# Order of ScalarE and VectorE work in the first three steps of the first attention

**Profile.** The page is one execution under the profiler, slowest core; times in us unless marked ns, Lnnn a source line. Parts: engine busy times, 40 slices in busy tenths (PEclk is TensorE's granted clock), DMA queues, the critical chain, the costliest instruction groups (busy, mean ns, idle before and its releaser), DMA issues. The chain is left out here.

```text
span 1803.3 us, 31943 instructions
## 1 busy us (share of the span) xinstructions
PE 1700.8 (94%) x12512; PEld 887.9 (49%) x12512; DVE 1235.8 (69%) x2352; ACT 718.5 (40%) x1295; POOL 484.6 (27%) x371
## 2 busy tenths in 40 slices
PE   5889999999999999999999999998899999999998
PEld 2444555555555555554555444444444444444443
DVE  5776666565656556566556577686888888888873
ACT  5443333333333333332334322334444445454442
POOL 0142560803507117057100000000023332232334
PEclk9899999999999999999999999999999999999999
DMA  6122251421403214126220311012534544344340
GB/s 240 36 59 71 57 167 21 133 59 53 136 13 110 79 25 164 25 66 184 68 83 13 135 24 24 1 24 82 173 62 90 85 77 90 71 82 88 67 86 18
DMA packets 231213, 141.52 MB, mean 78 GB/s; under 512 B 215072, under 2 KB 215328, under 8 KB 223136
## 3 DMA queue, kind: packets, MB, share of 16 engines
q1 hardware_dynamic: 163488, 122.77, 25.0%
q10 hardware_dynamic: 67584, 16.79, 5.5%
HBM read 65.60 MB, written 20.97 MB: 48 GB/s over the span
## 5 line engine op out<-in xcount | busy, mean ns | idle before, releaser
L763 PE MATMUL bank<-R 128*128 128x512 f16 (+1 forms) x7152 | 1300.3, 341 | 28.1 <-DVE R L1651 8.8
L763 PEld LDWEIGHTS bank<-R 128*128 128x128 f16 x7152 | 584.7, 98 | 680.9 <-issue 35.6
L1651 DVE SCALAR_TENSOR_TENSOR R<-bank,biases,R 128x512 f16<-128x512 f32 x288 | 204.7, 746 | 224.3 <-ACT R L1229 181.4
L625 POOL TENSOR_TENSOR R<-R 128x512 f32<-128x512 f32 x112 | 144.7, 1292 | 344.1 <-ACT R L1437 342.8
L1229 ACT ACTIVATE R<-bank,biases 128x512 f16<-128x512 f32 x128 | 87.6, 686 | 261.7 <-PE bank L763 252.1
L512 POOL TENSOR_SCALAR R<-R 128x2048 f32<-128x2048 f32 (+1 forms) x20 | 33.0, 1651 | 415.8 <-PE bank L763 351.5
L1437 ACT ACTIVATE R<-R,msk 128x512 f32<-128x512 f32 x128 | 90.5, 718 | 114.3 <-DVE R L2002 114.2
L763 PE MATMUL bank<-CT,R 128*128 128x512 f16 x384 | 95.1, 401 | 23.0 <-DVE CT L1625 11.8
L1663 DVE SCALAR_TENSOR_TENSOR R<-bank,R 64x512 f16<-64x512 f32 x64 | 44.0, 688 | 98.7 <-ACT R L1237 98.3
L1736 DVE SCALAR_TENSOR_TENSOR X<-bank,X 128x512 f32<-128x512 f32 x128 | 86.8, 683 | 32.2 <-PE bank L763 32.1
L1237 ACT ACTIVATE R<-bank 64x512 f16<-64x512 f32 x128 | 75.6, 591 | 54.1 <-PE bank L763 52.9
(11 more groups left out here) (160 smaller groups left out, 1649.2 us busy)
## 6 DMA issues: line engine op xcount, KB each, us to landing
R<-in_wB SPq DMA_DIRECT2D x16, 1024.0 KB, 5.6
R<-in_wX SPq DMA_DIRECT2D x16, 1024.0 KB, 4.8
w_split<-AW SPq DMA_DIRECT2D x16, 1024.0 KB, 4.8
R<-w_split SPq DMA_DIRECT2D x12, 1024.0 KB, 6.7
R<-in_ctxT SPq DMA_DIRECT2D x4, 1024.0 KB, 10.0
X<-in_x SPq DMA_DIRECT2D x4, 1024.0 KB, 13.5
out<-X SPq DMA_DIRECT2D x16, 256.0 KB, 2.0
R<-in_wB SPq DMA_DIRECT2D x7, 512.0 KB, 5.6
```

Of the source, the lines that this page charges most:

```text
L625: g.tensor_tensor(acc, acc, tmp[:, e % 2, :], ALU.add).then_inc(e_acc, 1)
L763: last = pe.matmul(dst, a(sa), b(sb_), start=(k == 0), stop=(k == m - 1))
L1651: v.scalar_tensor_tensor(out=dst, in0=src, scalar=bias, in1=hi, op0=ALU.add, op1=ALU.subtract).then_inc(done, 1)
```

**Timings so far.**

| | before |
|---|---|
| median of three runs | 1801.63 us |
| profiled execution | 1805.07 us, span 1803.3 us |
| TensorE matmuls busy | 1700.8 us (94%) |
| VectorE busy | 1235.8 us (69%) |
| ScalarE busy | 718.5 us (40%) |
| GpSimd busy | 484.6 us (27%) |
| mean granted TensorE clock | 0.985 |

**Task.**

```python
x = x + _L0_xattn_ref(_layernorm(x), ctx_4096, Wq, bq, Wkv, bkv, Wo, bo)
x = x + _L0_ffn_ref(_layernorm(x), ...)
x = x + _L1_xattn_ref(_layernorm(x), ctx_4096, ...)
x = x + _L1_ffn_ref(_layernorm(x), ...)

# _L0_xattn_ref
q = (query @ Wq + bq).reshape(B, L, NKV, G, HDIM)
k_, v_ = jnp.split(kv @ Wkv + bkv, 2, axis=-1)
scores = jnp.einsum('blkgd,bmkd->bkglm', q, k) * scale
attn = jax.nn.softmax(scores, axis=-1)
o = jnp.einsum('bkglm,bmkd->blkgd', attn, v).reshape(B, L, NHEAD * HDIM)
return o @ Wo + bo
```

**Modification.** In steps 0 to 2 ScalarE issues the two transposes after the context's high part and after projection 2, and no longer ahead of both. In steps 0 and 1 VectorE writes the low part of projection 2 ahead of the statistics, and no longer behind them. No operation is added or left out.

```diff
@@ ScalarE, b_step
                 phi(1)
                 if early:
                     proj(1)
-                    turn(0)
-                    turn(1)
                     act.wait_ge(raw_in[s % 2], (32, 16, 48)[s])
                     sc.activation(CT[:, s + 1, 0].rearrange("p k n -> p (k n)"), raw[:, s % 2, :], ACT.Copy).then_inc(ctx_hi, 1)
                 else:
@@
                     turn(1)
                     proj(1)
                 proj(2)
+                if early:
+                    turn(0)
+                    turn(1)
                 if norm is not None:
                     chunk_root(act, norm // TC)
                 proj(3)
@@ VectorE, b_step
                     dve.wait_ge(ctx_hi, s + 2)
                     v.tensor_tensor(CT[:, s + 1, 1].rearrange("p k n -> p (k n)"), raw[:, s % 2, :],
                                     CT[:, s + 1, 0].rearrange("p k n -> p (k n)"), ALU.subtract).then_inc(ctx_lo, 1)
-                stats()
-                if not (isinstance(s, int) and s < NC - 1):
-                    proj(1)
-                proj(2)
+                if isinstance(s, int) and s < 2:
+                    proj(2)
+                    stats()
+                else:
+                    stats()
+                    if not (isinstance(s, int) and s < NC - 1):
+                        proj(1)
+                    proj(2)
                 proj(3)
```

**Outcome.** The edit hardly moved the run time (-0.22%).

With the change the kernel takes 1796.38 us (median of 22 runs, 1792.86 to 1803.76); the kernel before, run beside it, takes 1802.01 us (22 runs, 1796.38 to 1805.67). The ratio is 0.9978 with a 95% interval of 0.9968 to 0.9988: about 4 us, 0.22%, faster. The single runs of each kernel scatter by 9 to 11 us, more than twice the gain, so single traces are read here stage by stage and not by their span.

What follows compares the result with a forecast made beforehand. TensorE, busy for 94% of the span, was taken as the bound. Gains of 1.3 (step 1), 1.6 (step 0) and 0.2 us (step 2) sum to 3.1, less about 0.6 for the low clock: 2.5 us won, 1799.1 us, range 1795.8 to 1802.0.

Steps and rivals of the forecast that it cites:

- the first wait: TensorE's 5.45 us idle ahead of step 1's key projection; the change was to start that projection 3.2 us earlier, not all kept.
- step 0: 1.6 us: Forecast gain of about 1.6 us in step 0: step 1's pattern with a little slack before its second wait.
- step 1 wins 1.3 us: Forecast gain in step 1, set by VectorE's chain, which ends TensorE's wait ahead of the second half of value weighting.
- the chain moves by only 1.3 us: Step 1, VectorE's statistics to output parts: start 2.1 us earlier, but projection 2 (0.74 us) stands ahead, leaving 1.3.
- the low clock: TensorE restarting at the low clock after the wait that is left; about 0.6 us taken off the summed 3.1.
- this way, with 7.8 us lost: Low clock doubling second weighting and value projection in two steps, time about 1806 us; slower by over 0.2% given 0.07.
- step 2 wins 0.2 us: Forecast gain in step 2, which has no statistics and where the wait is 0.23 us.
- a delay of the chain, 0.74 us a step: VectorE's projection 2 standing ahead of the statistics, counted as 0.74 us against their 2.1 us earlier start.

**Why the prediction was right, and where its steps were not.**

**The main cause.** The gain is ScalarE's: converting the context ahead of issuing the transposes starts VectorE's low part, its statistics and everything behind them 2 us earlier. With ScalarE's new order alone, in steps 0 to 2, the kernel took 1795.17 us, ratio 0.9963 (0.9948 to 0.9977). With VectorE's new order alone, projection 2 ahead of the statistics in steps 0 and 1, it took 1805.38 us, ratio 1.0023 (1.0009 to 1.0037). The two halves work against each other, and the full change, 0.9978 (0.9968 to 0.9988), keeps what is left.

**The time.** 1799.1 us was forecast with a range of 1795.8 to 1802.0; 1796.38 was measured. A gain of 2.5 us was forecast and the ratio says about 4. Faster by over 0.2% had been given a chance of 0.28; the measured 0.22% lies just beyond that edge, and its interval, 0.12 to 0.32%, on both sides of it. In the one trace after the change the three steps became 2.6 us shorter. That this is so near the 2.5 is luck: steps 1 and 2 were forecast to win 1.3 and 0.2 us, and they lost 1.8 and won 3.2.

**Right: the first wait does not bring its 3.2 us.** The forecast said that the key projection would start 3.2 us earlier and that TensorE would then wait for VectorE's chain (statistics, Newton steps, normalisation, output parts) ahead of the second half of the value weighting. In step 1 the key projection began 16.3 us after the scores, 4.9 us earlier than the 21.2 before. The wait ahead of the second weighting went from none to 4.10 us in step 0 and from 1.43 to 8.23 in step 1.

**Near, in step 0: 1.6 us.** It won 1.2. The second weighting began 2.5 us earlier, and slower matmuls behind it took back 1.3.

**Wrong: step 1 wins 1.3 us.** It lost 1.8. Two terms failed. The first is "the chain moves by only 1.3 us", which took VectorE's durations as fixed. The Newton steps did begin 1.55 us earlier in the step, but one of them now began 0.15 us after GpSimd had begun to convert weights (105.49 against 105.34), and took 1.78 us in place of 0.17. The normalisation of two tiles took 3.40 us; it had met GpSimd in the kernel before too, with 4.09 us. Together they cost 0.9 us more than before, and the second weighting began only 0.65 us earlier in the step. A later normalisation that met GpSimd (1.87 us in place of 0.55) goes with another 0.4 us at the end of the step. The second term that failed, the larger one with 2.1 us, is the low clock, told below. With the load that starts GpSimd's conversions held back until the statistics were done, the same operations took 0.17 and 1.00 us and step 1 was 6.6 us shorter. Going by its 4.09 us, the kernel before could have won a part of that as well; it was not run with the hold.

That such a Newton step takes so long only beside GpSimd is shown by this hold. The slow step ended with GpSimd's operation, at 107.27 and 107.24 us, and so did the two slow ones with VectorE's new order alone, at 111.24 and 113.34 us against 111.23 and 113.32. The Trainium skill, SBUF — State Buffer, section "SBUF: two separate sides", states that VectorE, in a 2-port mode or with two inputs from SBUF, and GpSimd share one pair of ports, that the first to start holds it for its whole instruction, and that the other waits for all of it. The traces agree: the Newton steps lost 1.5 to 1.7 us, and one of GpSimd's conversions takes 1.90.

**Wrong in size: the low clock.** 0.6 us were taken off for TensorE restarting at its lower clock, for both steps. The second weighting took 1.86 us in both (1.04 in step 0 and 1.25 in step 1 before) and the value projection 3.51 and 4.71 us (2.84 in both before). From the start of the second weighting to the start of the next projection this made 1.3 us more in step 0 and 2.1 in step 1, 3.4 together. The forecast had named this way, with 7.8 us lost, and given it few chances; somewhat under half of it came. The granted clock was 0.72 of full speed between 69 and 75 us with the full change, and 1.00 in the same window with ScalarE's new order alone, where TensorE had stood still and restarted ahead of the key projection instead. So the place of a wait matters. Ahead of the key projection, with ScalarE's new order alone, the low clock cost little in step 0: the output part that the second weighting needs was written by about 69.0 us, and the weighting began at 69.61, behind the slow key projection. An estimate from these rows and from the 0.14 us between such a write and the weighting is 0.4 to 0.5 us.

The Trainium skill, TensorE: Matmul & The Clock Gate, "Part 1: The HAM clock gate (the "warmup" mystery)", has two levels, 1.2 and 2.4 GHz, with the lower as the state after idling. The traces agree: 12 matmuls of 512 columns took 5.30 us after the long wait and 2.75 us behind busy stretches.

**Wrong: step 2 wins 0.2 us.** It won 3.2. The forecast took TensorE's wait of 3.1 us ahead of projection 3 as given, since the change doesn't touch what it waits for. But VectorE's low parts of the probabilities, which stood ahead of it, had taken 3.42 us beside GpSimd's additions of a bias. After the change they took 1.46 us. The wait became 1.6 us shorter, and behind it the projection took 2.76 us in place of 4.45, so about half of the 3.2 us is TensorE's clock.

Two things parted the low parts from GpSimd. GpSimd's work starts when the context's low part frees a buffer, so it moved ahead: its last addition of the bias ended at 139.63 instead of 143.57. And VectorE reached the low parts 1.1 us later, at 140.10, because step 1 had grown. With ScalarE's new order alone GpSimd ended as early, at 139.02, but VectorE came to the low parts at 136.15, they took 3.43 us, and step 2 won only 0.3 us. So the win of step 2 came in part out of the loss of step 1; the two together took 65.3 us, 66.0 with ScalarE's new order alone and 66.8 before. With the load held back the low parts took 3.43 us and step 2 took 24.09 us, as before the change (24.08). ScalarE's new order in step 2 alone gave 0.45 us of the 3.2. It is needed, though, to keep the rest: with VectorE's new order alone the low parts were as quick (1.48 us), but the key projection then waited 2.54 us for VectorE, and step 2 took 24.20 us.

**Not said by the forecast: that half of the change costs time.** Its sum counted VectorE's reordering only as a delay of the chain, 0.74 us a step, and counted nothing for the key projection's earlier start. So by its own sum ScalarE's new order alone was the better change, and the forecast did not draw this. VectorE's new order alone made step 0 1.1 us and step 1 4.6 us longer.

**What stays open.** The three steps do not explain all of the times. ScalarE's new order with the load held back made them 6.6 us shorter, but the ratio is 0.9988; ScalarE's new order alone made them 3.4 us shorter, and the ratio stands for about 6.7 us. From there to the end the kernel took 1650.9 us in the first trace and 1644.6 us in the second, and a step near 840 us, told in the last section, was 5 to 7 us longer in the first. How often that comes in each kernel was not measured, so how much of the full change's 4 us is the 2.6 of the three steps and how much is this event stays open.

**What to carry to other kernels.**

Follow the released engine to its next wait before moving a producer forward: an operation put ahead of a long chain helps one consumer and delays all that the chain feeds. Starting the shared input of both (here ScalarE's conversion) earlier had a smaller price here: with it alone the first half of the weighting started 0.7 to 0.9 us later, behind the later transposes. And when a change frees a buffer earlier or later, look at what the freed buffer starts: here one Newton step that began 0.15 us behind GpSimd took 1.78 us in place of 0.17, and low parts that began behind GpSimd's last addition took 1.46 us in place of 3.42. Look for such meetings in the kernel before as well: it paid 4.09 us for a normalisation that takes 1.00 us by itself.

**What the runs showed of the hardware that was not expected.**

Tiny operations can pay as much as large ones beside GpSimd: a VectorE operation on four numbers a partition took 1.67 to 1.87 us in place of 0.15 to 0.17.

The issue of two DMA transposes can hold ScalarE for over 8 us. In step 26, near 840 us, where the change alters nothing, the kernel before had this (timelines of ScalarE's and SyncE's queues):

```profile
843.92 8.50 ACTq L1275 DMA_TRANSPOSE AW<-AW  x2
...
843.37 0.35 SPq L360 DMA_DIRECT2D w_split<-AW  x1
```

And with ScalarE's new order alone:

```profile
839.85 5.00 ACTq L1275 DMA_TRANSPOSE AW<-AW  x2
...
840.86 0.35 SPq L360 DMA_DIRECT2D w_split<-AW  x1
```

In six of the eight traces SyncE issued its store 0.55 us before the transposes; their issue then took 8.1 to 9.0 us, and the step, from second weighting to second weighting, 34.5 to 36.4 us. In the other two traces SyncE came 1.0 us after them, the issue took 5.0 us, and the step 29.2. The kernel with step 2's order alone is one of these two and the kernel before one of the six, though they do nearly the same work up to there. By the rows the order goes back to VectorE: ahead of the transposes one multiplication took 1.60 to 1.69 us and the low parts 3.34 us in the six traces, 0.69 and 2.61 us in the two. So a matter of 1.5 us in the order of two queues goes with 5 to 7 us of one step, more than the change brought. No run changed this order alone, so the cause is not shown; it may be a part of the scatter of the runs.
